# Row statistics, filler matmuls and stores of a six-stage transformer kernel rearranged at the stage boundaries

**Profile.** One profiled execution on the slowest core, in us unless ns is written; L12 is line 12 of the kernel. 1 busy time (PEld: TensorE's weight loads), 2 busy tenths in 40 slices (PEclk: granted clock), 3 DMA queues, 4 the chain that ended last, 5 costly groups with the idle time before them and its releaser, 6 DMA issues. The chain is left out here.

```text
span 498.5 us, 8707 instructions; the slowest of 8 cores (490.4 to 498.5 us)
## 1 busy us (share of the span) xinstructions
PE 448.4 (90%) x3187; PEld 346.2 (69%) x3187; DVE 281.8 (57%) x680; ACT 255.7 (51%) x527; POOL 159.1 (32%) x135
## 2 busy tenths in 40 slices
PE   5806999999999999999898899999889888999993
PEld 4804678667777777777665567769867776788882
DVE  4187473375555555555488788949428435444442
ACT  4462353544344344344486868775154447566661
POOL 3000475000653545599127000030009110344520
PEclk9855997899999999999999999979999889999998
DMA  7902980005599996600300000000196000456400
GB/s 192 239 24 83 235 206 1 1 1 137 150 326 274 324 288 180 175 1 1 129 0 1 0 2 0 2 0 1 31 251 148 1 9 1 112 149 181 116 1 23
DMA packets 27142, 49.81 MB, mean 100 GB/s; under 512 B 4091, under 2 KB 20068, under 8 KB 26236
## 3 DMA queue, kind: packets, MB, share of 16 engines
q1 hardware_dynamic: 27100, 49.26, 36.2%
HBM read 48.92 MB, written 0.29 MB: 99 GB/s over the span
## 5 line engine op out<-in xcount | busy, mean ns | idle before, releaser
L1112 DVE TENSOR_TENSOR ex_lo<-PS,ex_hi 128x372 bf16<-128x372 f32 x108 | 58.9, 545 | 70.7 <-ACT ex_hi L1075 70.2
L761 POOL TENSOR_TENSOR ex_ul<-ex_f 128x1536 bf16<-128x1536 f32 (+1 forms) x18 | 39.2, 2179 | 151.6 <-DMA ex_fd<-ex_down_dram 151.6
L1031 PE MATMUL PS<-ex_fd,ex_hi 128*124 128x192 bf16 x324 | 80.6, 249 | 2.5 <-DVE ex_lo L1112 2.5
L1033 PE MATMUL PS<-ex_fd,ex_lo 128*124 128x192 bf16 x324 | 80.0, 247 | 0.0
L1032 PE MATMUL PS<-ex_dl,ex_hi 128*124 128x192 bf16 x324 | 78.9, 244 | 0.0
L1075 ACT ACTIVATE ex_hi<-PS 128x372 bf16<-128x372 f32 x108 | 51.9, 481 | 38.6 <-DVE PS L1098 37.1
L1010 PE MATMUL PS<-ex_xh,ex_f 128*128 128x372 bf16 x168 | 53.6, 319 | 1.7 <-DVE ex_lo L1112 1.2
L1014 PE MATMUL PS<-ex_xr,ex_rl 128*128 128x372 bf16 x168 | 53.9, 321 | 0.0
L1013 PE MATMUL PS<-ex_xr,ex_f 128*128 128x372 bf16 x168 | 53.9, 321 | 0.0
L1012 PE MATMUL PS<-ex_xh,ex_ul 128*128 128x372 bf16 x168 | 53.8, 320 | 0.0
L1011 PE MATMUL PS<-ex_xl,ex_f 128*128 128x372 bf16 x168 | 53.7, 320 | 0.0
(11 more groups left out here) (300 smaller groups left out, 857.1 us busy)
## 6 DMA issues: line engine op xcount, KB each, us to landing
ex_f<-ex_up_dram SPq DMA_DIRECT2D x28, 384.0 KB, 8.7
ex_fd<-ex_down_dram SPq DMA_DIRECT2D x18, 576.0 KB, 10.1
ex_f<-ex_up_dram SPq DMA_DIRECT2D x10, 768.0 KB, 7.0
ex_f<-ex_up_dram SPq DMA_DIRECT2D x16, 192.0 KB, 5.2
mm_wr<-mm_wr_dram SPq DMA_DIRECT2D x1, 2304.0 KB, 15.4
mm_wi<-mm_wi_dram SPq DMA_DIRECT2D x2, 1024.0 KB, 12.5
at_w<-at_w_dram SPq DMA_DIRECT2D x4, 480.0 KB, 7.1
tok<-txt_dram SPq DMA_DIRECT2D x2, 924.0 KB, 12.8
```

The costliest lines, as they stand in the source:

```text
L761: po.tensor_tensor(self.ul[:, h, :], self.f0[:, h, :], self.high(self.f0, h, every), ALU.subtract)
L1031: pe.matmul(y, hi[:, c % NB, t], dh, start=(c == 0 and j != 1), stop=False)
L1033: ins = pe.matmul(y, lo[:, c % NB, t], dh, start=False, stop=(c == IC - 1 and j != 0))
L1112: v.tensor_tensor(lo[:, c % NB, :], up_bank(n), hi[:, c % NB, :], ALU.subtract).then_inc(lo_ready, 1)
```

**Timings so far.**

| | before |
|---|---|
| median of 3 runs | 502.09 us (500.53 to 505.7) |
| profiled execution: time | 500.26 us |
| profiled execution: span of the slowest core | 498.5 us (cores 490.4 to 498.5) |
| TensorE matmul busy | 448.4 us (90%) |
| VectorE / ScalarE / GpSimd busy | 281.8 / 255.7 / 159.1 us |
| granted TensorE clock, slowest core | 0.938 |

**Reference program.**

```python
h = tok(x, W, b)                         # 16x16 patches -> 192
h = concat([h, txt], axis=1)             # 16 + 77 = 93 tokens an item
h = h + attn0(layernorm(h))              # 12 heads; channel scale from max over the whole batch
h = h + ffn0(layernorm(h))               # 8 routed SwiGLU experts (top 2) + 2 shared, hidden 768
h = h + mixer(layernorm(h))              # conv, running sums, read-out, gated, @ W_out
g = layernorm(h)                         # second block, an inner module with two norms
x1 = g + attn1(layernorm(g)*ln1_g + ln1_b)
h = h + x1 + ffn1(layernorm(x1)*ln2_g + ln2_b)   # 8 GELU experts, top 2 weights
```

**Modification.** Six things. (1) The statistics of H's rows (bn_stats, bn_aggr) are made at the end of a stage, after each tile's last add, in a buffer that all stages share; the next stage's `Norm` starts with the root. The Sqrt table is loaded at the end of a stage, and the next table right after the root. (2) `x1` is evicted by VectorE, `x0` by ScalarE. (3) Fillers: 28 to 8 (experts), 28 to 10 (mixer), 52 to 30 (attention 2), and 8 to 5 after the transposes. (4) The last products are counted tile by tile, and VectorE adds tiles 0 and 1 when two are done; the mixer's last six go tile by tile. In the gated experts step 2 writes to bank 6. (5) Attention 2's weights are loaded during the mixer, into the mixer's input weights' buffers. (6) Three output DMAs, inside the last stage; the store stage is gone.

```diff
+class Spread:                       # one st / mv buffer for all stages
+    def sums(self, v, src, t):
+        return v.bn_stats(self.st[:, t * 6:(t + 1) * 6], src[:, t * D:(t + 1) * D])
+    def aggregate(self, v, t):
+        return v.bn_aggr(self.mv[:, t * 2:t * 2 + 2], self.st[:, t * 6:t * 6 + 6])
...
 class Norm:
     def vector(self, v, wait=None):
-        for t in range(NTILE):
-            v.bn_stats(...)
-        v.wait_ge(self.stats, NTILE)
-        for t in range(NTILE):
-            v.bn_aggr(...)
+        if not self.known:
+            ...
     def tensor(self, pe):
-        k.keep_busy(pe, 8)
+        k.keep_busy(pe, 5)
-    def scalar(self, act):
-        self.root(act)
...
+    def rows_a(self, act):          # x0 on ScalarE
...
+    def rows_b(self, v):            # x1 on VectorE
...
 def attention(...):
                     r = resid[:, j * D:(j + 1) * D]
-                    v.tensor_tensor(r, k.PS[0:TP, SB[j], 0:D], r, ALU.add)
+                    v.tensor_tensor(r, k.PS[0:TP, SB[j], 0:D], r, ALU.add).then_inc(s["y_added"], 1)
+                    v.wait_ge(s["y_added"], j + 1)
+                    spread.sums(v, resid, j).then_inc(s["stats"], 1)
+                    v.wait_ge(s["stats"], j + 1)
+                    spread.aggregate(v, j)
...
-                    act.preload_act_table(ACT.Sqrt)
                     outer.root(act)
-                    inner.scalar(act)
+                    inner.root(act)
+                    inner.rows_a(act)
...
+                act.preload_act_table(ACT.Sqrt)
...
-                    k.keep_busy(pe, 52)
+                    k.keep_busy(pe, 30)
...
 class Router:
     def scalar(self, act):
         act.activation(eb.xh[:, :], k.x0[:, :], ACT.Copy).then_inc(self.x_high, 1)
+        act.wait_ge(self.norm.x1_ready, 1)
         act.activation(eb.xr[0:D1, :], k.x1[0:D1, :], ACT.Copy).then_inc(self.x_high, 1)
-        act.preload_act_table(ACT.Exp)
...
 def experts(...):
     def up_bank(n):
-        return k.PS[:, UP[n % len(UP)], 0:GT]
+        return k.PS[:, 6 if gated and n == 2 else UP[n % len(UP)], 0:GT]
...
+                if out is not None:
+                    for j in (0, 2):
+                        sp.wait_ge(y_added, (n_exp - 1) * TPG + j + 1)
+                        sp.dma_start(out[:, j, :], k.H[:, j * D:(j + 1) * D]).then_inc(k.stored, 16)
+                    sp.wait_ge(k.stored, 16 * TPG)
...
+                        if n == n_exp * IC - 1:
+                            ins.then_inc(tile_mm, 1)
...
-                k.keep_busy(pe, 28)
+                k.keep_busy(pe, 8)
...
-                act.preload_act_table(ACT.Sqrt)
-                norm.scalar(act)
-                norm.done(act)
+                norm.root(act)
+                act.preload_act_table(ACT.Exp)
+                norm.rows_a(act)
+                act.wait_ge(norm.x0_ready, 1)
...
-                    v.wait_ge(down_mm, (e + 1) * IC)
+                    if e < n_exp - 1:
+                        v.wait_ge(down_mm, (e + 1) * IC)
+                    else:
+                        v.wait_ge(tile_mm, (2, 2, 3)[j])
...
 def memory_mixer(...):
                 sp.dma_start(sel[:, :, :, :], mw.sel_dram).then_inc(s["sel_in"], 16)
+                sp.wait_ge(s["z_mm"], NZ)
+                sync_work(sp)                # attention 2's weights
...
-                k.keep_busy(pe, 28)
+                k.keep_busy(pe, 10)
...
-                for c in range(NKC):
-                    for q in range(3):
-                        out_product(c, q)
+                for n in range(NWO - 6):
+                    for j in range(TPG):
+                        out_product(n, j)
+                for j in range(TPG):
+                    for n in range(NWO - 6, NWO):
+                        ins = out_product(n, j)
+                    ins.then_inc(s["tile_mm"], 1)
...
-                v.wait_ge(s["wo_mm"], NWO)
                 for j in range(TPG):
+                    v.wait_ge(s["tile_mm"], (2, 2, 3)[j])
...
+        aw = AttentionWeights(k, None, "at2_", a["at2_w"], a["at2_proj"], home=(mw.wi0, mw.wi1))
+        memory_mixer(k, "mm_", mw, spread, aw.load)
...
-        store(k, out)
```

More of the change, by code:

```diff
@@ L67, in phase @@
     @contextmanager
-    def phase(self):
+    def phase(self, last=False):
         self.sems = []
@@ L72, in phase @@
             yield ctx
+        if last:
+            return
         for sem in self.sems:
@@ L306, in _, with __init__ @@
                 act.activation(k.x1[0:D1, :], k.PS[0:D1, 7, 0:GT], ACT.Copy)
-class Norm:
-    def __init__(self, k, ctx, tag, src, xt, keep=None, gain=None):
-        self.k, self.src, self.xt, self.keep, self.gain = k, src, xt, keep, gain
+class Spread:
+    def __init__(self, k, ctx, tag):
         self.st = k.sb(ctx, tag + "st", [TP, NTILE * 6])
         self.mv = k.sb(ctx, tag + "mv", [TP, NTILE * 2])
+    def sums(self, v, src, t):
+        return v.bn_stats(self.st[:, t * 6:(t + 1) * 6], src[:, t * D:(t + 1) * D])
+    def aggregate(self, v, t):
+        return v.bn_aggr(self.mv[:, t * 2:t * 2 + 2], self.st[:, t * 6:t * 6 + 6])
+class Norm:
+    def __init__(self, k, ctx, tag, src, xt, keep=None, gain=None, spread=None):
+        self.k, self.src, self.xt, self.keep, self.gain = k, src, xt, keep, gain
+        self.known = spread is not None
+        self.spread = spread if self.known else Spread(k, ctx, tag)
+        self.st, self.mv = self.spread.st, self.spread.mv
         self.sd = k.sb(ctx, tag + "sd", [TP, NTILE])
@@ L325, in __init__ @@
         self.gb_in = k.sem(ctx, tag + "gb_in")
-        self.x_ready = k.sem(ctx, tag + "x_ready")
+        self.x0_ready = k.sem(ctx, tag + "x0_ready")
+        self.x1_ready = k.sem(ctx, tag + "x1_ready")
     def load(self, sp):
@@ L334, in vector @@
     def vector(self, v, wait=None):
-        st, mv, src = self.st, self.mv, self.src
-        if wait is not None:
-            v.wait_ge(wait, NTILE)
-        for t in range(NTILE):
-            v.bn_stats(st[:, t * 6:(t + 1) * 6], src[:, t * D:(t + 1) * D]).then_inc(self.stats, 1)
-        v.wait_ge(self.stats, NTILE)
-        for t in range(NTILE):
-            v.bn_aggr(mv[:, t * 2:t * 2 + 2], st[:, t * 6:t * 6 + 6]).then_inc(self.aggr, 1)
+        mv, src = self.mv, self.src
+        if not self.known:
+            for t in range(NTILE):
+                if wait is not None:
+                    v.wait_ge(wait, t + 1)
+                self.spread.sums(v, src, t).then_inc(self.stats, 1)
+            for t in range(NTILE):
+                v.wait_ge(self.stats, t + 1)
+                self.spread.aggregate(v, t).then_inc(self.aggr, 1)
         v.wait_ge(self.sd_ready, 1)
@@ L357, in tensor @@
         ins.then_inc(self.turned, 1)
-        k.keep_busy(pe, 8)
+        k.keep_busy(pe, 5)
         self.done(pe)
     def root(self, act):
-        act.wait_ge(self.aggr, NTILE)
+        if not self.known:
+            act.wait_ge(self.aggr, NTILE)
         act.activation(self.sd[:, :], self.mv[:, :].rearrange("p (t s) -> p t s", s=2)[:, :, 1], ACT.Sqrt,
                        bias=self.k.eps5[0:TP, :]).then_inc(self.sd_ready, 1)
-    def scalar(self, act):
+    def rows_a(self, act):
         k, gb = self.k, self.gb
-        self.root(act)
         if self.gain:
@@ L371, in scalar, with __init__ @@
         act.wait_ge(self.turned, 1)
[L372 to L378, removed]
+        if self.gain:
+            act.activation(k.x0[:, :], k.PS[:, 0, 0:GT], ACT.Identity, scale=gb[:, 0:1], bias=gb[:, 1:2]).then_inc(self.x0_ready, 1)
+        else:
+            act.activation(k.x0[:, :], k.PS[:, 0, 0:GT], ACT.Copy).then_inc(self.x0_ready, 1)
+    def rows_b(self, v):
+        k, gb = self.k, self.gb
+        if self.gain:
+            v.wait_ge(self.gb_in, 64)
+        v.wait_ge(self.turned, 1)
+        if self.gain:
+            v.tensor_scalar(k.x1[0:D1, :], k.PS[0:D1, 1, 0:GT], gb[0:D1, 2:3], gb[0:D1, 3:4], ALU.mult, ALU.add).then_inc(self.x1_ready, 1)
+        else:
+            v.tensor_copy(k.x1[0:D1, :], k.PS[0:D1, 1, 0:GT]).then_inc(self.x1_ready, 1)
     def done(self, e):
-        e.wait_ge(self.x_ready, 2)
+        e.wait_ge(self.x0_ready, 1)
+        e.wait_ge(self.x1_ready, 1)
 class AttentionWeights:
-    def __init__(self, k, ctx, tag, w, proj):
+    def __init__(self, k, ctx, tag, w, proj, home=None):
         cols = w.shape[1]
[L389 to L392, removed]
+        if home is None:
+            home = [k.sb(ctx, tag + n, [128, cols + D]) for n in ("wp0", "wp1")]
+        self.w0, self.p0 = home[0][:, 0:cols], home[0][:, cols:cols + D]
+        self.w1, self.p1 = home[1][:, 0:cols], home[1][:, cols:cols + D]
         self.loads = [(self.w0[:, :], w[0:128, :]), (self.w1[:, :], w[128:256, :]), (self.p0[:, :], proj[0:128, :]),
@@ L399, in load, with attention @@
             sp.dma_start(dst, src).then_inc(self.w_in, 16)
-def attention(k, tag, resid, aw, smooth=False, sync_work=None, pool_work=None, twice=None):
```

(91 more changed lines are left out.)

1 line of the change is left out of this document (removed).

**Effect.** The edit cost 3.0% of the run time.

The changed kernel took 517.76 us (median of 4, 515.75 to 559.94) against 501.70 us before (median of 4, 500.53 to 505.70): a ratio of 1.0297, 95% interval 1.0186 to 1.0409. The forecast of 495.1 us, between 491.0 and 499.5, was wrong in its direction.

A forecast was written before the change was run, and what follows sets the result against it. With TensorE busy 90% of the span, stage bodies keep their price and the change acts on the seams. Gains of 10.5 us less clock charges of 2 and 1.5 us: 502.1 - 7.0 = 495.1 us, 8 in 10 between 491.0 and 499.5.

The forecast's parts named there:

- the term for the clock: Fewer fillers put the low clock on real work: 2 us charged in experts 1, 1.5 us over mixer and last-stage heads.
- the worst case: Clock low at all four heads for about 5 us of each beyond the charge, taking 10 us back: 505 us.
- First expert stage: At its head, 8 fillers instead of 28, ready statistics and joint x eviction bring the first expert matmul 3.9 us earlier.
- the spare PSUM bank: In the gated expert stage, a spare bank was to bring about 0.8 us.
- Second attention: Before it, statistics move ahead, 52 fillers no longer hold the transposes, and weights are already loaded: 2.5 us gained.
- Mixer's head: Same pattern as before the second attention, with less slack: 1.6 us gained.
- Second expert stage's head: Almost nothing gained, 0.2 us, since eviction waited for the gain and bias DMA, still issued at the stage's start.
- End: Last add no longer waits for two others plus a stage boundary; a third as many bytes follow: 1.5 us gained.
- The net of 7.0 us: Whole kernel: 10.5 us of gains at the seams and in the gated stage, less the clock charges.

**Why the prediction was wrong.**

The main cause of the measured 3% is a granted clock of 0.81 of full speed on pairs of neighbouring cores, which strikes the kernel before as well. In the profiled execution of the changed kernel, cores 0, 1, 6 and 7 were held at it from about 250 us to 410 us and took 511 to 514 us, while cores 2 to 5 took 484 to 492 us, where the cores of the kernel before took 490 to 498 us. The metric is the slowest of eight cores, so one pair is enough. In the comparison that gave the 3%, all six executions of the changed kernel whose cores are listed had such a pair, and none of the four of before (500.5 to 505.7 us) took as long as an execution with one. Measured again later, side by side on two chips, 12 of 19 executions of the changed kernel had it and 16 of 28 of the kernel before (22 of 35 with a third chip). With it the changed kernel took 516.5 us against 523.1 us, without it 493.8 us against 503.6 us. Like for like the change makes the kernel 1.9% faster (ratio 0.9809, interval 0.9766 to 0.9852). The counts leave room for a small effect of the change on the chance, and what sets the 0.81 off is open.

The step that failed is the term for the clock. The prediction charged 3.5 us for short stretches at the lower level at the stage heads, and took as the worst case that "the clock falls at all four heads and stays low for about 5 us of each on real work", 505 us. It knew two levels, a high and a low one, and the low one only at stage heads. The third, 0.81, came while TensorE was fully busy and lasted some 160 us. Cores with it took 22.7 us longer (17.2 in the mixer, 5.5 in attention 2) than cores without it. The trace of before held no such stretch on any of its eight cores, so nothing in it priced this; but the range of 491.0 to 499.5 us stood for the slowest of eight cores on a time that rested on three executions.

The sum, by term, in means over cores: 8 of the kernel before, and the 4 of the changed kernel that were not held. Three other profiles of the changed kernel, with no core held, agree within 0.7 us on each head. A head is the time from the last product of one stage to the first one of the next.

- First expert stage. The prediction had 3.9 us gained at its head, less 2 us of lower clock, and 0.8 us by the spare PSUM bank, 2.7 us in all. Measured: 1.9 us at the head (8.17 to 6.24 us) and 0.2 us lost in the body, 1.7 us in all. The 3.9 us came from the slowest core. There the 28 fillers ran at the lower clock and held the transposes until 92.90 us, with the rows ready at 90.63. The same held on one other core; on the remaining six the fillers took 3.22 us, not 5.20, and the transposes started 0.28 us behind the last row and 0.87 us behind the first normalised tile, so that fewer fillers had less than 1 us to give. The charge for the clock was right in kind: in the changed kernel the first expert matmuls took 0.52 us instead of 0.32 on some cores. Over its four profiles the body took 142.0 to 142.2 us on 17 of 32 cores, against 142.6 us on all eight of before, and 143.0 to 143.2 us on the other 15, where the lower clock reached the expert matmuls. It took 142.0 us on all 16 cores of two profiles of the changed kernel with the old filler counts. So the body itself became 0.6 us shorter, which agrees with the spare bank's 0.8, though no run isolates the bank; and the lower clock took 1.2 us of it back on half of the cores.
- Second attention, 2.5 us. Measured 3.3 us, 10.06 to 6.75. The weights' DMA had ended the wait before the first product at 365.25 us; now the eviction of x does, after TensorE stood idle for 0.32 us.
- Mixer's head, 1.6 us. Measured 0.9 us in this profile and 0.3 to 0.6 us in three others. The last tile's sum and statistics now stand in the series ahead of it, and TensorE idled 2.16 us between the stages instead of 1.43. The clock was at its lower level at this head on 24 of 32 cores in the four profiles, on none of eight before. The mixer's body became 1.4 us longer in this profile (-0.5 to 1.3 us in the others).
- Second expert stage's head, 0.2 us. Measured 0.4 us, still behind the gain and bias DMA.
- End, 1.5 us. Measured 2.5 us, 8.00 to 5.50: three stores, one behind each add, and no stage boundary. No run separates the two.

The net of 7.0 us is borne out by the cores and executions that were not held: the mean span of such cores went from 494.5 to 487.7 us, 6.7 us less, between the profile of before and that of the changed kernel, and the time of such executions from 503.6 to 493.8 us later. That the sum comes so near is in part luck. The first expert stage and the mixer gave less than predicted, and the second attention and the end gave more.

The rearranged seams pay by themselves, the smaller filler counts only with them. With the old filler counts in the changed kernel the three executions without a held pair took 497.2 us in the median. The mixer's head was then 7.8 to 8.2 us, against 6.2 before and 5.3 to 5.9 with the new counts, since 28 fillers stood in front of transposes whose rows were ready. With the new counts alone in the kernel before it took 504.9 us, a ratio of 1.0012: the first expert stage's head became 0.8 us shorter and its body 1.0 to 1.3 us longer under the lower clock. Either part alone brings the lower clock to the mixer's head: it was there on 12 of 16 cores of two profiles with the new seams and the old counts, and on 14 of 16 with the old seams and the new counts.

**What to carry to other kernels.**

Look at the spans and clocks of all cores before a time is believed. A slower median with half of the cores faster than any of before need not mean a slower kernel, and a clock that is reduced for a hundred microseconds at full load must be counted over many executions of both kernels on one chip. Read a wait on several cores before it goes into a sum: here the 2.3 us that fillers seemed to cost on one core were there on two cores of eight. Fillers that run past the first real operand hold it back (with the old count in the shortened seam the transposes started 2.15 us behind the first tile, against 0.06 us with the new one where the clock was high), so when a seam is shortened their count should come down with it. Gains at seams are read by cutting each core's trace at the first and last matmul of a stage, which shows 2 us in a run whose total moved by 16 the other way.

**What the runs showed of the hardware.**

The granted clock has a value of 0.81 that is neither of the two levels 1.2 and 2.4 GHz. It fell on neighbouring pairs (0 and 1, 2 and 3, 4 and 5, 6 and 7), on one to four of them in an execution. Three profiles hold it, ten cores in all. In them both cores of a pair went down within 0.3 us of each other, each by the time since its own start. It began in the mixer, at 250 to 252 us in the first profile of the changed kernel and at 299 to 312 us in the two others, never in the 140 us of bf16 expert matmuls before. It ended at 410 to 413 us in that first profile, at the head of the last stage, and at 458 to 471 us, inside that stage, in the others, where the stage's body took 4.2 and 5.4 us more on the held cores than on the rest. How often it came varied more by occasion than by kernel: the changed kernel with its old filler counts had it in one of four executions on one chip and then in eight of eight on another.
